# Sharing the PSUM copies of a DLRM tower between two engines, with DMAs for the pair pieces and a ninth table looked up

### What is the reference?

```python
e = jnp.stack([tbl_0[ids[:, 0]], ..., tbl_25[ids[:, 25]]], axis=1)
combined = jnp.concatenate([dense[:, None, :], e], axis=1)          # 512 x 27 x 128
inter = jnp.einsum('bnd,bmd->bnm', combined, combined)[:, triu_i, triu_j]   # k=1
z = jnp.concatenate([dense, inter, dense], axis=1)                  # 512 x 607
h = jnp.maximum(z @ W_top1 + b_top1, 0.0)                           # 512
h = jnp.maximum(h @ W_top2 + b_top2, 0.0)                           # 256
y = h @ W_top3
```

### Which lines change?

A ninth table, of 1250 rows, is looked up, so 17 fields and 68 gathers are left. The lookup ids are 16-bit words, and the lookup uses 128 partitions instead of 125. Each turned bank is copied by both engines, half each, and the source and destination are walked in the other order. Both engines also share each group. For tiles 0 to 2 the stage holds all 26 columns, and 12 DMAs per tile instead of 8 place them; only tile 3 keeps the 16 small copies per group. The order of TensorE's steps is new, and the last tile's layers 1 and 2 interleave, in banks of PSUM that are free by then.

```diff
-LOOKUP_ROWS = 1000
-LOOKED_UP = [f for f in range(N_FIELDS) if VOCAB[f] == LOOKUP_ROWS][:8]
+LOOKED_UP = ([f for f in range(N_FIELDS) if VOCAB[f] == 1000][:8]
+             + [f for f in range(N_FIELDS) if VOCAB[f] == 1250][:1])
...
-VC = 8
-VP = LOOKUP_ROWS // VC
+VP = 128
+VCS = [-(-VOCAB[f] // VP) for f in LOOKED_UP]
+VC = max(VCS)
 LOADS = 3
 VC_ACT = 2
+VC_DVE = [vc - VC_ACT for vc in VCS]
+KINDS = sorted(set(VCS))
+ROW_AT = [sum(KINDS[:KINDS.index(vc)]) for vc in VCS]
+ROW_COLS = sum(KINDS)
...
-GRAM_BUFS = 4
+GRAM_BUFS = 2
...
+SHORT_PARTS = [(q, 0, CHUNKS * (q + 1), 0, CHUNKS, CHUNKS * q + 1, 0) for q in range(QS)]
+ALL_PARTS = PARTS + SHORT_PARTS
...
+def table_parts(k):
+
+    n = VCS[k] // 2 if k == 0 else VCS[k]
+    return [(c, n) for c in range(0, VCS[k], n)]
...
 ORDER = """
-t0 t1 t2 g0 t3 t4 g1 t5 g2 g3 t6 t7 g4 g5 t8 g6 g7 t9 t10 a0/0 a0/1 g8 t11 a0/2 a0/3 g9 t12 b0
-a1/0 t13 a1/1 a1/2 g10 c0 t14 a1/3 g11 t15 b1 g12 c1 t16 g13 g14 t17 a2/0 g15 a2/1 a2/2 a2/3 d3 b2
-a3/0 a3/1 a3/2 a3/3 c2
+t0 t1 g0 t2 t3 g1 g2 t4 t5 g3 g4 t6 t7 g5 g6 t8 g7 t9 g8 a0/0 a0/1 a0/2 a0/3 t10
+b0 g9 t11 c0 a1/0 g10 a1/1 a1/2 a1/3 t12 b1 g11 t13 c1 g12 t14 g13 t15 a2/0 g14 a2/1 a2/2 a2/3 d3/0
+d3/1 d3/2 t16 b2 g15 c2 d3/3 a3/0 a3/1 a3/2 e3/0 a3/3 e3/1 e3/2 e3/3
 """
-STEPS = {"d": "dense", "t": "turn", "g": "gram", "a": "layer1", "b": "layer2", "c": "layer3"}
+STEPS = {"d": "dense", "t": "turn", "g": "gram", "a": "layer1", "b": "layer2",
+         "e": "layer2 part", "c": "layer3"}
 
 SCHEDULE = [(STEPS[x[0]], *map(int, x[1:].split("/")), 0)[:3] for x in ORDER.split()]
 ACT_PARTS = 3
-EARLY_TURNS = (5, 6)
-WD_AFTER = 9
+EARLY_TURNS = (6, 7)
+WD_AFTER = 3
...
-            bid = early("bid", [128, LOADS, BATCH], I32)
+            bid = early("bid", [128, LOADS, BATCH], I16)
...
-        stage = sb("stage", [N, 2, LONG, TILE])
+        stage = sb("stage", [N, 2, NJ, TILE])
...
-        ps_turn = psum("ps_turn", [128, 2, BANK_BLOCKS, UNIT])
+        ps_turn = psum("ps_turn", [128, 2, 2, BANK_BLOCKS, UNIT])
         ps_gram = psum("ps_gram", [128, GRAM_BUFS, 512])
...
+        last_l1 = [x.rearrange("p f b -> p (f b)") for x in (ps_turn[:, (BANKS - 2) % 2, 0, 0:TILE // UNIT, :],
+                                                             ps_turn[:, (BANKS - 2) % 2, 1, 0:TILE // UNIT, :],
+                                                             ps_turn[:, (BANKS - 1) % 2, 0, 0:TILE // UNIT, :])]
+        last_l1.insert(2, ps_gram[:, GROUPS % GRAM_BUFS, 0:TILE])
+        last_l2 = [ps_mlp[:, n, 0:TILE] for n in range(M2)]
+        last_l3 = ps_turn[0:1, (BANKS - 1) % 2, 1, 0:TILE // UNIT, :].rearrange("p f b -> p (f b)")
...
                 eng.dma_start(folded[32 * q + row:32 * q + row + n, t, c:c + cs, :].rearrange("p c b -> p (c b)"),
-                              stage[i:i + n, t % 2, j - SHORT - 1:j - SHORT - 1 + cs, :].rearrange("p j b -> p (j b)"))\
+                              stage[i:i + n, t % 2, j - 1:j - 1 + cs, :].rearrange("p j b -> p (j b)"))\
...
-                sp.dma_start(bid[:, b, :], lookup_ids[k:k + 1, :].broadcast_to((128, BATCH))).then_inc(s_bid[b], 16)
-                src = tables[k].rearrange("(p c) d -> p c d", c=VC)
-                for p0, p1 in ((0, VP // 16 * 16), (VP // 16 * 16, VP)):
-                    sp.dma_start(tab[p0:p1, b], src[p0:p1]).then_inc(s_tab[b], 16)
+                if k:
+                    sp.dma_start(bid[:, b, :], lookup_ids[k:k + 1, :].broadcast_to((128, BATCH))).then_inc(s_bid[b], 16)
+                src = tables[k].rearrange("(p c) d -> p c d", c=VCS[k])
+                for c, n in table_parts(k):
+                    sp.dma_start(tab[:, b, c:c + n], src[:, c:c + n])                        .then_inc(s_tab[b] if c + n == VCS[k] else s_first_half, 16)
...
             for t in range(TILES):
-                fold(sp, t, PARTS[ACT_PARTS:] if t == TILES - 1 else PARTS, s_fold[t])
+                fold(sp, t, PARTS[ACT_PARTS:] if t == TILES - 1 else ALL_PARTS, s_fold[t])
...
-        def copy_turned(eng, copy, n):
+        def copy_turned(eng, copy, n, e):
 
             eng.wait_ge(turned, n + 1)
-            for i, u, f, w in segments(n):
-                dst = fields_t[:, u * UNIT:(u + 1) * UNIT, 1 + K + f:1 + K + f + w].rearrange("p b f -> p f b")
-                last = copy(dst, ps_turn[:, n % 2, i:i + w, :])
-            last.then_inc(turn_copied[n % 2], 1)
-
-        def spread_grams(eng, copy, v, g0=0, g1=STRIPS):
+            for i, u, f, w in segments(n, e):
+                last = copy(fields_t[:, u * UNIT:(u + 1) * UNIT, 1 + K + f:1 + K + f + w],
+                            ps_turn[:, n % 2, e, i:i + w, :].rearrange("p f b -> p b f"))
+            last.then_inc(turn_copied[e], 1)
+
+        def spread_grams(eng, copy, v, e):
 
             eng.wait_ge(gram_ready, v + 1)
             t = v // GROUP_TILES
             if t >= 2:
-                eng.wait_ge(s_fold[t - 2], 16 * len(PARTS))
-            e = int(g0 > 0) if v == GROUPS - 1 else v % 2
+                eng.wait_ge(s_fold[t - 2], 16 * len(ALL_PARTS))
 
             def strip(g):
                 at = g * RUN + v % GROUP_TILES * PER_STRIP
                 grams = ps_gram[32 * g:32 * g + N, v % GRAM_BUFS, 0:PER_STRIP * NJ].rearrange("p (b j) -> p j b", j=NJ)
                 return grams, slice(at, at + PER_STRIP)
 
-            for g in range(g0, g1):
+            for g in (2 * e, 2 * e + 1):
                 grams, to = strip(g)
-                last = copy(stage[:, t % 2, :, to], grams[:, SHORT:])
+                j0 = SHORT if t == TILES - 1 else 0
+                last = copy(stage[:, t % 2, j0:, to], grams[:, j0:])
             last.then_inc(staged[e], 1)
-            for g in range(g0, g1):
+            if t < TILES - 1:
+                return
+            for g in (2 * e, 2 * e + 1):
                 grams, to = strip(g)
                 for q in range(QS):
                     rows_q = CHUNKS * (q + 1)
...
                 if k == K:
-                    copy_turned(act, copy, 1)
+                    for n in range(len(EARLY_TURNS)):
+                        copy_turned(act, copy, n, 1)
...
-                if step == "turn" and n % 2 == 0:
-                    copy_turned(dve, copy, n)
+                if step == "turn":
+                    copy_turned(dve, copy, n, 0)
...
-                if step == "gram" and n % SUBS == SUBS - 1 and n // SUBS % 2 == 0:
-                    spread_grams(dve, copy, n // SUBS)
-                if step == "gram" and n == UNITS - 1:
-                    spread_grams(dve, copy, GROUPS - 1, 0, STRIPS // 2)
+                if step == "gram" and n % SUBS == SUBS - 1:
+                    spread_grams(dve, copy, n // SUBS, 0)
...
-                    pe.wait_ge(spread[v % 2], (v - GRAM_BUFS) // 2 + 1)
+                    for e in range(2):
+                        pe.wait_ge(staged[e], v - GRAM_BUFS + 1)
                 copied(bank_of(u))
-                if bank_of(u):
-                    copied(bank_of(u) - 1)
...
-                    pe.wait_ge(s_fold[t], 16 * len(PARTS))
+                    pe.wait_ge(s_fold[t], 16 * len(ALL_PARTS))
...
+            def layer2_part(t, m):
+                if m == 0:
+                    pe.wait_ge(h1_placed, M1 * t)
+                    pe.wait_ge(y_ready, t)
+                pe.wait_ge(h1_last[m % 2], m // 2 + 1)
+                for n in range(M2):
+                    last = nc.tensor.matmul(last_l2[n], w2_sb[:, m, n * 128:(n + 1) * 128],
+                                            h1[:, t % 2, m, :], start=(m == 0), stop=(m == M1 - 1))
+                    if m == M1 - 1:
+                        last.then_inc(l2_ready, 1)
...
+                    if m == 0:
+                        for e in range(2):
+                            pe.wait_ge(spread[e], GROUP_TILES - 1)
+                    copied(BANKS - 1 if m == M1 - 1 else BANKS - 2)
+                    layer1_dense(n, m, last_l1[m])
...
-        "lookup_ids": ids[:, LOOKED_UP].T,
+        "lookup_ids": ids[:, LOOKED_UP].T.copy().view(np.int16)[:, ::2],
```

More of the change, by code:

```diff
@@ L28 @@
 I32 = mybir.dt.int32
+I16 = mybir.dt.int16
 ALU = mybir.AluOpType
@@ L78, with segments @@
          (3, 12, 20, 0, 3, 15, 0), (0, 23, 9, 0, 2, 13, 0), (0, 23, 4, 2, 1, 13, 9), (0, 27, 5, 2, 1, 14, 9)]
+SHORT_PARTS = [(q, 0, CHUNKS * (q + 1), 0, CHUNKS, CHUNKS * q + 1, 0) for q in range(QS)]
+ALL_PARTS = PARTS + SHORT_PARTS
 H1, H2 = 512, 256
 M1, M2 = H1 // 128, H2 // 128
+def table_parts(k):
+    n = VCS[k] // 2 if k == 0 else VCS[k]
+    return [(c, n) for c in range(0, VCS[k], n)]
 def bank_of(u):
     return (G * (u + 1) - 1) // BANK_BLOCKS
-def segments(n):
-    at, end = n * BANK_BLOCKS, min((n + 1) * BANK_BLOCKS, UNITS * G)
+def segments(n, e):
+    at = n * BANK_BLOCKS + e * BANK_BLOCKS // 2
+    end = min(at + BANK_BLOCKS // 2, UNITS * G)
     while at < end:
@@ L93, in segments @@
         w = min(G - f, end - at)
-        yield at - n * BANK_BLOCKS, u, f, w
```

(130 more changed lines are left out.)

### Where does the old version spend its time?

One profiled execution on the slowest core, in us unless ns is written; L12 is line 12 of the kernel. 1 busy time (PEld: TensorE's weight loads), 2 busy tenths in 40 slices (PEclk: granted clock), 3 DMA queues, 4 the chain that ended last, 5 costly groups with the idle time before them and its releaser, 6 DMA issues.

```text
span 169.4 us, 3454 instructions
## 1 busy us (share of the span) xinstructions
PE 91.3 (54%) x1432; PEld 75.1 (44%) x1432; DVE 66.2 (39%) x181; ACT 66.3 (39%) x145; POOL 74.2 (44%) x76
## 2 busy tenths in 40 slices
PE   0099999959931011000101011785296979678694
PEld 0077877747811000000000001673296979467693
DVE  0596889488220000000000000797720683459131
ACT  3596999598520000000000000486096225945210
POOL 2777777887777777777777730000000000000000
PEclk9999999996995555555555555569659999999999
DMA  4999988993212112121121210001000000100100
GB/s 91 268 256 294 262 251 244 229 385 112 58 48 62 46 46 62 46 59 49 46 61 51 55 38 0 0 13 29 5 17 22 4 0 4 29 14 0 41 0 0
DMA packets 6869, 13.98 MB, mean 83 GB/s; under 512 B 2353, under 2 KB 3037, under 8 KB 6854
## 3 DMA queue, kind: packets, MB, share of 16 engines
q1 hardware_dynamic: 4465, 8.97, 19.3%
q0 software_dynamic: 2304, 4.72, 10.6%
q10 hardware_dynamic: 85, 0.08, 0.2%
HBM read 13.16 MB, written 0.00 MB: 78 GB/s over the span
## 4 chain that ended last, share of the span: by engine, by line
another core or an unknown queue 36%; ACT 19%; PE 17%; DVE 13%; issue 7%; DMA 3%; ACTq 2%; SPq 1%
DVE folded L286 6%; ACT away L319 5%; ACT folded L292 4%; ACT hi L292 4%; DVE fields_t L262 3%; DMA tab<-tbl 3%; DVE stage L280 3%; PE ps_gram L456 3%; ACT hot L323 3%; PE ps_mlp L466 2%; PE ps_mlp L489 2%; PE ps_mlp L511 2%; ACTq L213 2%; PE ps_mlp L515 2%
## 5 line engine op out<-in xcount | busy, mean ns | idle before, releaser
L253 POOL DMA_INDIRECT rows<-store,idx_sb x72 | 74.0, 1028 | 24.6 <-issue 21.6
L456 PE MATMUL ps_gram<-fields_t 128*27 128x26 f32 x1024 | 17.4, 201 | 42.6 <-issue 32.5
L292 ACT ACTIVATE fields_t<-ps_turn 128x64 f32<-128x64 f32 (+7 forms) x16 | 10.7, 768 | 67.7 <-remote 59.4
L262 DVE COPY fields_t<-ps_turn 128x512 f32<-128x512 f32 (+7 forms) x16 | 10.5, 726 | 65.4 <-remote 59.0
L456 PEld LDWEIGHTS ps_gram<-fields_t 128*27 128x27 f32 x1024 | 14.1, 115 | 47.0 <-issue 36.9
L439 PE MATMUL ps_turn<-ident,rows 128*128 128x128 f32 x72 | 15.0, 332 | 20.1 <-issue 19.6
L511 PE MATMUL ps_mlp<-hot,hi 125*128 125x512 f32 x64 | 18.7, 440 | 10.7 <-ACT hi L292 8.3
L372 DVE TENSOR_SCALAR hot<-bid,row_sb 125x512 fp32r<-125x512 int32 x48 | 20.0, 482 | 6.0 <-DMA bid<-lookup_ids 2.8
L439 PEld LDWEIGHTS ps_turn<-ident,rows 128*128 128x128 f32 x72 | 10.2, 168 | 22.7 <-issue 21.5
L511 PEld LDWEIGHTS ps_mlp<-hot,hi 125*128 125x128 f32 x64 | 12.8, 209 | 14.7 <-ACT hi L292 8.3
L515 PE MATMUL ps_mlp<-hot,lo 125*128 125x512 f32 x64 | 17.9, 428 | 0.0
(11 more groups left out here) (32 smaller groups left out, 53.1 us busy)
## 6 DMA issues: line engine op xcount, KB each, us to landing
tab<-tbl SPq DMA_DIRECT2D x8, 448.0 KB
bid<-lookup_ids SPq DMA_DIRECT2D x8, 256.0 KB
rows<-store,idx_sb POOLq DMA_INDIRECT x72
w_folded_sb<-w_folded SPq DMA_DIRECT2D x1, 768.0 KB
w_sb<-w SPq DMA_DIRECT2D x1, 512.0 KB
tab<-tbl SPq DMA_DIRECT2D x8, 52.0 KB
dense_sb<-dense_t SPq DMA_DIRECT2D x1, 256.0 KB
wd<-w_dense_a SPq DMA_DIRECT2D x1, 256.0 KB
```

The costliest lines, as they stand in the source:

```text
L253: pool.indirect_dma_start(out=rows[:, m, :], out_offset=None, in_=store[:, :], in_offset=bass.IndirectOffsetOnAxis(ap=idx_sb[:, m:m + 1], ...
L262: last = copy(dst, ps_turn[:, n % 2, i:i + w, :])
L292: return nc.scalar.activation(dst, src, ACT.Copy)
L456: last = nc.tensor.matmul(ps_gram[32 * g:32 * g + N, v % GRAM_BUFS, at:at + NJ], fields_t[:, b, :], fields_t[:, b, 1:N], start=True, stop= ...
```

### How long did it take before?

| | |
|---|---|
| time, median of 3 | 171.95 us (171.41 to 172.24) |
| the profiled execution: its time, its span | 171.18 us, 169.4 us |
| TensorE matmul busy | 91.3 us (54%) |
| VectorE, ScalarE, GpSimd busy | 66.2, 66.3, 74.2 us |
| indirect DMAs | 72 |
| short-column copies, VectorE and ScalarE | 72 of 203 ns, 56 of 201 ns |
| chain that ended last, largest share | unknown queue, 36% |

### What happened to the run time?

The edit cost 4.9% of the run time.

| | before | after |
|---|---|---|
| time, median of 10 runs each | 171.99 us | 181.94 us |
| range of the runs | 171.21 to 172.87 us | 179.79 to 185.07 us |
| ratio, 95% interval | | 1.0492 (1.0447 to 1.0537) |
| the profiled execution: its time, its span | 171.18 us, 169.4 us | 185.04 us, 183.2 us |
| VectorE, ScalarE busy | 66.2, 66.3 us | 58.2, 61.3 us |

The changed kernel is slower by 5%. Its ten runs fall into five of up to 181.2 us and five of 182.7 us or more: the ratio compares the mean of the shorter five, 180.4 us, with 172.0 us before, and the profiled execution is one of the longer.

What follows compares the result with a forecast made beforehand. Two stretches were taken to set the time: the slow one, tied to GpSimd's gathers, and the one after the release, with serial copies on the copying engines. 172 - 5 - 6 - 3 + 5 = 163 us, range 150 to 174 us.

Steps and rivals of the forecast that it cites:

- the end as a gain of 3 us: At the end: layer 1's dense part no longer stands behind the short copies and layers 1 and 2 interleave, 3 us off.
- DMAs of tile 2, 5 us given back: Tile 2's 12 DMAs need nearly 10 us, layer 1 comes only some 5 us of TensorE work after its grams: 5 us lost.
- Shared copies, 6 us: After the release: a group's copies take about 1.3 us instead of 5, TensorE becomes the limit, 6 us off.
- Four gathers fewer, 5 us: Slow stretch: release tied to the end of the gathers, 4 of 72 gone, moving it from 106.7 to about 101.5 us.
- The way to a slower kernel that was named: Slow stretch tied to TensorE's instruction stream, beginning 4 us later; DMA waits eat the rest: about 176 us; slower given 0.21.

### Why was the prediction wrong?

**The main cause of the 10 us.** The new order of TensorE's steps puts the last two grams among and behind layers 1 and 2 of tile 2. That holds up the last tile, whose DMAs can't start before the last gram, and it uses up the work that had covered the wait for them. From the sixth of the eight groups complete to the last group complete the changed kernel took 22.2 us, before 10.7. With only three steps (the last two grams and the turn between them) moved ahead of layer 1 of tile 2, the changed kernel took 174.5 us for 181.9, and its two waits of 6.2 and 5.2 us for DMAs shrank to one of 0.5. The kernel before, with its last grams put late in the same way and nothing else changed, took 180.2 us for 171.5, and 18.2 us between the same two events. Part of it is the clock. Behind both waits the matmuls ran at the lower of the two levels (1.2 GHz): the granted clock was 0.50 from 156 to 160 us and from 173 to 176 us, after TensorE had stood idle, while before it was 1.00 from the sixth group to the end. Layer 1 of the last tile began with 12 matmuls in 2.90 us that took 1.50 with the three steps moved. By the Trainium skill ("TensorE: Matmul & The Clock Gate", Part 1) the slow level is the default and activity lifts it. The trace agrees, with 0.77 us for a pair of matmuls right after the first wait and 0.39 six us later.

**The step that failed: the new order was priced as one wait of 5 us, and the end as a gain of 3 us.** The prediction took the dense part, freed from its place behind the short copies, and the interleaved layers for a gain, and asked only how long tile 2 waits. It didn't follow the new order to the last gram. There 46 matmuls of tile 2's layers and of the dense part had moved from behind the last gram to ahead of it, with the wait for tile 2. Yet from the last gram to the end it took 16.4 us, before 16.2. The dense part no longer stood in the way (1.45 us of wait before), but the layers that had filled the last tile's DMA time were already done, and a wait of 5.2 us came in their place. Stage by stage, the profiled executions differ by -2.4 us up to the release of the copying engines (forecast -5), +4.5 from there to the sixth group (forecast -6), +11.5 to the last group (forecast +5) and +0.2 behind it (forecast -3).

**DMAs of tile 2, 5 us given back: right as a wait, too small as a price.** The forecast was a layer 1 that waits some 5 us for 12 DMAs. Measured: 6.2 us, the twelve issued in 8 us at about 0.7 each and 2 us to land. But the count was not the lever. With the short columns copied again and 8 DMAs per tile the wait was 0.6 us and the kernel took 180.5; with the last grams early, 12 DMAs cost nothing that was seen (174.5 against 175.4 with 8). What cost was what stood behind the wait in TensorE's order.

**Shared copies, 6 us: not seen.** The copies did become as cheap as forecast: about 1.1 us for a group on each engine. From the release to the sixth group, VectorE's busy time fell from 22.4 to 12.8 us and ScalarE's from 18.1 to 11.7. Yet the stretch grew from 35.6 to 40.1 us in the profiled run, and took 36.9 in the run with the three steps moved, whose instructions up to there are the same. TensorE was busy 27.1 of the 35.6 us before, so some 8.5 us of idle time were to be had, and less than 2 of them came. Its waits for copied banks did shrink, from 7.5 to 1.7 us in that run. But idle time for which the profile shows no releaser grew from 1.4 to 3.8 us, and about as many matmuls (841 for 824) took 30.2 us for 27.1, with a granted clock of 0.78 for 0.82. With the three steps moved and the short copies back as well, the copying engines were busy 18.6 and 18.0 us in this stretch and it took 36.2 us: their time is not what sets it. What does was not isolated.

**Four gathers fewer, 5 us: half.** The slow stretch did end earlier, but by 2.4 us (104.5 for 106.9; 103.3 to 104.9 in the three other runs with 68 gathers). Four times 1.25 us was counted from the regular pace of the end. The first gather went out at 4.95 us instead of 3.37, because the indices landed later, the mean pace was 1.37 us for 1.33, and so the last went out at 96.55 instead of 98.07, 1.5 us earlier.

**The way to a slower kernel that was named happened only in its lesser half.** It had the slow stretch tied to TensorE's instruction stream and ending 4 us later. It ended 2.4 us earlier. The DMA waits that were to eat the rest did come, for the reason above.

**What stays open.** With the three steps moved, two of four runs took 171.9 and 173.1 us and two 175.8 and 176.1, against 171.5 before: nothing is gained, and whether 1 or 3 us are still lost isn't settled, though less is spent on copies and gathers. From the last group to the end it takes 18.0 us there, before 16.2, and layer 1 of tile 2 begins it at a granted clock of 0.50. Just ahead of that, TensorE waits 4.8 us in all for copied banks, 1.5 in the changed kernel. No run was made with the ninth lookup, the shared copies or the two gram buffers in place of four alone; from the release on, no wait of TensorE is put down to a gram buffer.

### What carries over to other kernels?

When an order of work is changed, follow the last producer of the last tile through it first: whatever stands between it and the end is serial, and independent work of earlier tiles belongs behind it, as filling for the last transfers, not ahead of it. Price a wait by what stands behind it in that engine's order, and by the clock that the idle time costs afterwards, not by its length alone. And a busy share that can be halved on the helpers is worth at most the idle time of the engine that is the limit; here that was 8.5 us, and less than 2 came.

### What did the hardware show beside this?

The long slow stretch is in all the traces, and it is odder than it looked. In the kernel after, the timeline has the second pair of turns (8 transposes) done on TensorE by 60.14 us, while both copying engines, which wait for nothing but those turns, start at 104.51:

```profile
55.30 1.08 PE L465 MATMUL ps_turn<-ident,rows 128*128 128x128 f32 x3 [0.52 <-issue]
57.41 1.09 PE L465 MATMUL ps_turn<-ident,rows 128*128 128x128 f32 x3 [1.03 <-issue]
59.55 0.59 PE L465 MATMUL ps_turn<-ident,rows 128*128 128x128 f32 x2 [1.04 <-issue]
...
104.51 0.68 ACT L313 ACTIVATE fields_t<-ps_turn 128x256 f32<-128x256 f32 x2 [56.30 <-remote]
104.51 0.89 DVE L280 COPY fields_t<-ps_turn 128x64 f32<-128x64 f32 x4 [59.55 <-remote]
```

In all six traces the release came after the last gather had been issued: 8.8 us after it before (98.07 to 106.9), 8.0 us after it here (96.55 to 104.5), and 5.9 to 9.0 us in the others. The delay is not fixed: with the three steps moved the last gather went out 0.9 us later than here (97.40) and the release came 1.2 us earlier (103.3). So the gathers may be what holds the release, but that is not shown, as no run changed the gathers alone. What holds TensorE, or the news of its work, while GpSimd issues gathers at full pace was not found; at some 57 us it is the largest thing left in this kernel.
